# Splitting the first expert product of a two-layer mixture-of-experts kernel into high and low parts

## What was changed

`w1h` receives the weights of the first product rounded to the single-pass type fp32r (ScalarE, four blocks), and `w1s` is overwritten with what the rounding left (GpSimd, four blocks, ahead of the first send). ScalarE's copy of the transposed lines now writes fp32r as well, into the upper half of `hTh`; a new step of VectorE, `lines_low`, subtracts it from the bank in PSUM and writes the rest into `hTl`. The first product of a tile becomes three single-pass products that add up in one bank: high lines by high weights, high lines by low weights, low lines by high weights. TensorE waits for `lines_low` in place of `lines_stored`.

```diff
--- before.py
+++ after.py
@@ -147,6 +147,7 @@
         hTh = sb("hTh", [P, 4 * BLK], F32R)
         hTl = sb("hTl", [P, 4 * BLK], F32R)
         w1s = sb("w1s", [P, E * HID])
+        w1h = sb("w1h", [P, E * HID], F32R)
         w2s = sb("w2s", [P, E * CH, D])
         K = sb("K", [P, NG, L], F32R)
         Q = sb("Q", [P, NG, L], F32R)
@@ -193,7 +194,9 @@
         Vst = VH[:, 0:1024]
         hf = VH[:, 1024:2048].rearrange("p (u n) -> p u n", u=2)
         pbf = PB[:].rearrange("p a j n -> p (a j n)")
-        hTs = VH[:, 0:1024].rearrange("p (u n) -> p u n", u=2)
+        hTs = hTh[:, 2 * BLK:4 * BLK].rearrange("p (u n) -> p u n", u=2)
+        hTsl = hTl[:, 2 * BLK:4 * BLK].rearrange("p (u n) -> p u n", u=2)
+        w1l = w1s[:].bitcast(F32R)
         ys = pbf[:, 2048:3584].rearrange("p (u n) -> p u n", u=3)
         sqs = pbf[:, 3584:5120].rearrange("p (u n) -> p u n", u=3)
         rls = pbf[:, 5120:6144].rearrange("p (u n) -> p u n", u=2)
@@ -308,7 +311,7 @@
             "empty_ready", "emptied0", "emptied1", "emptied2", "emptied3", "tri_ready", "tri_step", "rows_ready", "rows_turned", "rows_stored",
             "lgs_done", "d2_ready", "ed2_ready", "both_ready", "rank_done", "dest_ready", "tw_ready",
             "sent0", "sent1", "sent2", "sent3", "line0", "line1", "line2", "line3", "line4", "line5",
-            "lines_turned", "lines_stored", "hidp_done", "rlp_done", "unitp_turned", "sqp_done", "yp_done", "yg_stored",
+            "w1_high", "w1_split", "lines_turned", "lines_stored", "lines_low", "hidp_done", "rlp_done", "unitp_turned", "sqp_done", "yp_done", "yg_stored",
             "scale_ready", "rows_early", "both_early", "tiles_ready", "early_step", "places_early",
             "weights_ready", "mix_step", "pool_mixed", "kept0", "kept1", "kept2", "back00", "back01", "back10", "back11", "back20", "back21", "back30", "back31", "mixed", 
             "act_filled", "act_taken", "max_filled", "max_taken", "pv_done", "acc_stored",
@@ -585,6 +588,11 @@
                 pl.tensor_tensor(lo[:], wq4[:, s], hi[:].bitcast(F32), ALU.subtract).then_inc(G_("wqk_split"), 1)
             for n in range(6):
                 residual_add(n)
+            pl.wait_ge(G_("w1_high"), 4)
+            for k in range(4):
+                c = slice(k * BLK, (k + 1) * BLK)
+                ins = pl.tensor_tensor(w1l[:, c], w1s[:, c], w1h[:, c].bitcast(F32), ALU.subtract)
+            ins.then_inc(G_("w1_split"), 1)
             send(0, 0)
             for n in range(6, NBLK):
                 residual_add(n)
@@ -850,6 +858,12 @@
                 w = min(TG, RT - TG * g) * P
                 act.activation(hTs[:, n % 2, 0:w], line_bank[:, 0:w], ACT.Copy).then_inc(G_("lines_stored"), 1)
 
+            def first_weights_high():
+                act.wait_ge(G_("w1_loaded"), 16)
+                for k in range(4):
+                    c = slice(k * BLK, (k + 1) * BLK)
+                    act.activation(w1h[:, c], w1s[:, c], ACT.Copy).then_inc(G_("w1_high"), 1)
+
             def result_out(f, b, g):
                 n = RGROUPS * sparse_index(f, b) + g
                 act.wait_ge(G_("yp_done"), 2 * n + 2)
@@ -891,6 +905,7 @@
             def experts_begin():
                 for n in range(NBLK - 1):
                     square_sums(n)
+                first_weights_high()
                 for u in range(2):
                     rows_out(0, 0, u)
                 square_sums(NBLK - 1)
@@ -1285,6 +1300,14 @@
                     else:
                         ins.then_inc(G_("mixed"), 1)
 
+            def lines_low(f, b, g):
+
+                n = RGROUPS * sparse_index(f, b) + g
+                dve.wait_ge(G_("lines_stored"), n + 1)
+                w = min(TG, RT - TG * g) * P
+                dve.tensor_tensor(hTsl[:, n % 2, 0:w], line_bank[:, 0:w], hTs[:, n % 2, 0:w].bitcast(F32), ALU.subtract
+                                  ).then_inc(G_("lines_low"), 1)
+
             def relu_pair(f, b, q):
                 n = PAIRS * sparse_index(f, b) + q
                 dve.wait_ge(G_("hidp_done"), n + 1)
@@ -1322,9 +1345,12 @@
                 batch_weights(0, 1)
 
             def experts(f):
+                lines_low(f, 0, 0)
                 for s in range(PAIRS * B):
                     b, q = divmod(s, PAIRS)
                     relu_pair(f, b, q)
+                    if q % 2 == 0 and s + 2 < PAIRS * B:
+                        lines_low(f, *divmod(s // 2 + 1, RGROUPS))
                     for route, k in routed_beside(f, s):
                         if k < 4:
                             if k == 0 and f == 0:
@@ -1643,7 +1669,7 @@
                 n = RGROUPS * sparse_index(f, b) + g
                 pe.wait_ge(G_(f"line{g}"), 16 * (sparse_index(f, b) + 1))
                 if n:
-                    pe.wait_ge(G_("lines_stored"), n)
+                    pe.wait_ge(G_("lines_low"), n)
                 for i in range(min(TG, RT - TG * g)):
                     r = TG * g + i
                     ins = pe.transpose(line_bank[:, i * P:(i + 1) * P], lines_in[b][:, r, :], ident)
@@ -1653,13 +1679,16 @@
 
                 n = PAIRS * sparse_index(f, b) + q
                 group = RGROUPS * sparse_index(f, b) + q // 2
-                pe.wait_ge(G_("lines_stored"), group + 1)
+                pe.wait_ge(G_("lines_low"), group + 1)
                 if n >= 2:
                     pe.wait_ge(G_("rlp_done"), n - 1)
                 for r in range(2 * q, min(RT, 2 * q + 2)):
-                    ins = pe.matmul(big[:, n % 2, r % 2 * HID:(r % 2 + 1) * HID],
-                                    hTs[:, group % 2, r % TG * P:(r % TG + 1) * P], w1s[:, ds(expert_at[b, r], HID)],
-                                    start=True, stop=True)
+                    units = big[:, n % 2, r % 2 * HID:(r % 2 + 1) * HID]
+                    high, low = (v[:, group % 2, r % TG * P:(r % TG + 1) * P] for v in (hTs, hTsl))
+                    wh, wl = (v[:, ds(expert_at[b, r], HID)] for v in (w1h, w1l))
+                    pe.matmul(units, high, wh, start=True, stop=False)
+                    pe.matmul(units, high, wl, start=False, stop=False)
+                    ins = pe.matmul(units, low, wh, start=False, stop=True)
                 ins.then_inc(G_("hidp_done"), 1)
 
             def units_turned(f, b, q):
@@ -1743,7 +1772,7 @@
                 batch_rank(0, 1)
                 for u in range(2):
                     turn_rows(0, 2, u)
-                pe.wait_ge(G_("w1_loaded"), 16)
+                pe.wait_ge(G_("w1_split"), 1)
                 pe.wait_ge(G_("w2_loaded"), 16)
 
             def routed_late(kk):
```

## What the kernel has to compute

```python
def _L0_ffn_ref(x, router_w, w1, w2):          # 8 experts, 128 -> 256 -> 128, top 2
    logits = jnp.einsum('btd,ed->bte', x, router_w)
    top_vals, top_idx = jax.lax.top_k(logits, K)
    top_w = jax.nn.softmax(top_vals, axis=-1)
    xf = x.reshape(N, Dd)
    h = jnp.einsum('nd,edh->enh', xf, w1)
    h = jnp.square(jax.nn.relu(h))
    y = jnp.einsum('enh,ehd->end', h, w2)
    ...                                        # the two chosen results of each row, weighted
x = x + _L0_ffn_ref(_layernorm(x, axis=-1), ...)
```

## The kernel as it stood

| | kernel before |
|---|---|
| time, median of 3 (lowest to highest) | 1417.49 us (1415.51 to 1420.57) |
| profiled execution: time, span | 1418.43 us, 1416.6 us |
| granted TensorE clock, mean | 0.854 of full |
| TensorE matmul busy | 1103.3 us (78%) |
| VectorE busy | 899.4 us (63%) |
| ScalarE busy | 756.7 us (53%) |
| GpSimd busy | 546.4 us (39%) |

### One profiled run, no edit

How to read it: one execution, slowest core, us unless ns; L and a number is a source line. 1 busy time by engine, 2 the same in 40 slices (tenths; PEclk the granted TensorE clock), 3 DMA queues, 4 the chain that set the end, 5 groups by cost and what they waited for, 6 DMA issues and landing times.

```text
span 1416.6 us, 24066 instructions
## 1 busy us (share of the span) xinstructions
PE 1103.3 (78%) x9003; PEld 639.3 (45%) x9003; DVE 899.4 (63%) x1868; ACT 756.7 (53%) x1482; POOL 546.4 (39%) x633
## 2 busy tenths in 40 slices
PE   2743657558799999999999999999999697656760
PEld 1443656457433434343334444444433356555660
DVE  7484232244578889989988889888899413323222
ACT  1021122123158888878877888888889442212220
POOL 2037344526455544332522433223320421444444
PEclk8665777779559999999999999999999757888886
DMA  4612123132100000000000000000000101322423
GB/s 146 204 36 73 49 88 99 60 93 56 31 23 9 1 2 1 1 1 2 1 2 1 1 2 1 2 2 1 2 1 1 49 31 32 103 73 78 110 59 109
DMA packets 74798, 57.92 MB, mean 41 GB/s; under 512 B 7603, under 2 KB 68150, under 8 KB 74550
## 3 DMA queue, kind: packets, MB, share of 16 engines
q1 hardware_dynamic: 66494, 39.60, 9.4%
q0 software_dynamic: 8192, 16.79, 3.9%
HBM read 27.73 MB, written 28.57 MB: 40 GB/s over the span
## 4 chain that ended last, share of the span: by engine, by line
PE 58%; DVE 16%; another core or an unknown queue 10%; issue 7%; ACT 4%; POOL 3%; DMA 1%; SPq 0%; POOLq 0%; DVEq 0%; ACTq 0%
PE acc L1863 15%; DVE mxp L1392 10%; PE six L1834 9%; PE six L1660 5%; PE misc L1834 5%; PE six L1671 3%; PE acc L1685 3%; PE six L1685 2%; ACT PB L970 2%; PE six L1649 1%; PE six L1581 1%; PE six L1847 1%; PE six L1800 1%; PE six L1597 1%
## 5 line engine op out<-in xcount | busy, mean ns | idle before, releaser
L1392 DVE TENSOR_REDUCE mxp<-six 128x2 f32<-128x1024 f32 x512 | 599.4, 1219 | 83.1 <-PE six L1847 78.1
L970 ACT ACTIVATE PB<-six 128x512 f32<-128x512 f32 x675 | 381.3, 598 | 100.0 <-PE six L1834 51.2
L1863 PE MATMUL acc<-PB,Vg 128*32 128x256 f32 x4096 | 341.2, 406 | 21.9 <-ACT SC L957 13.9
L1834 PE MATMUL six<-Q,K 32*128 32x512 f32 x675 | 280.5, 512 | 6.2 <-issue 6.1
L1847 PE MATMUL six<-K,Q 32*128 32x512 f32 x1024 | 265.1, 520 | 13.1 <-DVE mxp L1392 12.1
L1294 DVE TENSOR_SCALAR PB<-six 128x512 f32<-128x512 f32 x96 | 64.1, 669 | 315.2 <-PE six L1660 160.4
L970 ACT ACTIVATE PB<-misc 128x512 f32<-128x512 f32 x349 | 208.5, 597 | 49.8 <-PE six L1834 25.8
L867 ACT ACTIVATE PB<-six 128x512 f32<-128x512 f32 x96 | 55.7, 580 | 315.8 <-remote 191.6
L534 POOL DMA_INDIRECT xs<-hbs,dest x128 | 123.7, 966 | 160.3 <-DVE dest L1267 123.4
L1834 PE MATMUL misc<-Q,K 32*128 32x512 f32 x349 | 178.7, 512 | 6.2 <-ACT PB L970 5.4
L1834 PEld LDWEIGHTS six<-Q,K 32*128 32x128 f32 x675 | 111.7, 187 | 156.8 <-issue 82.3
(11 more groups left out here) (290 smaller groups left out, 1350.3 us busy)
## 6 DMA issues: line engine op xcount, KB each, us to landing
yd<-PB SPq DMA_DIRECT2D x40, 256.0 KB
xs<-turned SPq DMA_DIRECT2D x4, 1472.0 KB, 12.3
K<-xs SPq DMA_DIRECT2D x20, 256.0 KB
Q<-xs SPq DMA_DIRECT2D x20, 256.0 KB
x<-in_x SPq DMA_DIRECT2D x4, 512.0 KB, 6.5
SC<-in_w_om SPq DMA_DIRECT2D x1, 2048.0 KB, 12.3
xs<-hbs,dest POOLq DMA_INDIRECT x128
out<-x SPq DMA_DIRECT2D x8, 256.0 KB
```

Of the source, the lines that this page charges most:

```text
L970: act.activation(PB[:, s % 3, j, :], scores, ACT.Exp).then_inc(G_("act_taken"), 1)
L1392: dve.reduce_max(dst, taken_slot("max", s, i).rearrange("p (a n) -> p a n", a=2), AX.X).then_inc(G_("max_taken"), 1)
L1834: pe.matmul(bank, K[rows, G % NG, t * P:(t + 1) * P], Q[rows, G % NG, u * BLK:(u + 1) * BLK], start=True, stop=True).then_inc(G_("act_fill ...
L1863: ins = pe.matmul(acc[RB * j:RB * (j + 1), n], Vg[:, G % 2, t, j, :], PB[:, s % 3, j, n], start=(t == 0 and half == 0), stop=(t == TPB - 1 ...
```

## On the chip

The edit cost 0.84% of the run time.

| | before | changed kernel |
|---|---|---|
| time, median (lowest to highest) | 1417.49 us (1406.29 to 1420.98) | 1429.23 us (1418.27 to 1437.73) |
| ratio to before, 95% interval | | 1.0084 (1.0056 to 1.0113) |
| profiled execution: time, span | 1418.43, 1416.6 us | 1424.59, 1422.6 us |
| TensorE matmul busy | 1103.3 us | 1084.2 us |
| VectorE busy | 899.4 us | 933.4 us |

The account below looks back on a forecast made before the run. No single engine was held full: TensorE limits runs of pairs, GpSimd's indirect transfers the waits between. Of 20 to 25 us taken from TensorE about a third, 8 us, would reach the path: 1409 us, range 1397 to 1421.

Parts of the forecast that it names:

- The split of the weights falls into idle time: Before GpSimd's first send: four times 0.60 us on ScalarE and 1.3 us on GpSimd, within GpSimd's idle 7.61 us.
- The detour over ScalarE and VectorE just fits: Expert layers, group of two pairs: takes 4.8 us now; making the low lines fits into the 4.4 us left.
- 32 us of work: VectorE in the expert layers: 46 subtractions of 0.69 us each, on an engine busy a third of these stages.
- The six short products: A pair's first product on TensorE: 0.69 us in place of 0.87, if weight loads stay hidden.
- 17 us, nearer 25: TensorE's saving over 92 pairs at 0.18 us each; the higher figure counts the stretches at half clock.
- About 8 us: Gain on the path: a third or so of the 20 to 25 us taken from TensorE.
- The long waits: Between runs of pairs every engine waits until GpSimd's indirect transfers have moved lines: 18.46, 13.94 and 13.80 us.
- The strongest way to the other side: TensorE: six products take 0.9 us or more, later lines stall it 46 times 0.3 us: 1430 us; slower given 0.15.

## Afterwards

### Why the prediction was wrong

The prediction was 1409 us, faster; the kernel took 1429.23 us, 0.84% slower. The main cause: the extra subtractions that make the low parts (GpSimd's of the weights, once, and VectorE's of the lines, 48 times) cost more than the cheaper products save at the end. Without GpSimd's subtraction of the weights the ratio to the kernel before fell from 1.0084 to 1.0041, without VectorE's subtraction of the lines to 1.0014, without both to 0.9999 (0.9969 to 1.0029); the split of the weights alone, added to the kernel before, gave 1.0050. So three steps failed: both subtractions were put at nothing, and 8 us of gain were to reach the end.

1. "The split of the weights falls into idle time." This step failed. It falls into idle time of GpSimd and ScalarE, but beside the routing on VectorE, for which the first send waits: three small steps took 1.10, 1.32 and 1.37 us in place of 0.17, 0.17 and 0.36, 3.1 us together. The split alone measured 0.50% (0.15 to 0.86), about 7 us; added to the kernel with the single-pass products and no lines' subtraction it measured 1.7 us, inside the noise. Both agree with the 3.1 us, neither shows them. The routing products that follow ran at a granted clock of 0.50 in the changed kernel, 3.52 us in place of 1.90, but they took 3.51 without GpSimd's subtraction too, so that part is not GpSimd's.

2. "The detour over ScalarE and VectorE just fits": a group's next lines were to be copied by ScalarE and subtracted by VectorE before TensorE needs them. For TensorE this held: it waits for the low lines three times, 4.0 us in sum. The step failed for VectorE, which takes its work in order. Put early, the subtraction makes it stand before ScalarE's copy (74.3 us in sum, 23.1 of it at the start of a layer) ahead of the next layer norm's steps and the adding of results, and the next relu comes late. Nine pairs in the first layer, where VectorE has such work beside the pairs, took 24.9 us in place of 22.3 at full clock; nine pairs in the second layer, where it mostly has none, 19.8 in place of 19.1. Put one relu later, it made TensorE wait instead, ten times and 16.7 us in sum, and the ratio was 1.0136. Its 32 us of work (48 subtractions, counted as 46) were called off the path because VectorE is a third busy there; the average said nothing about the order. By the medians this is the larger of the two costs (1427.81 against 1421.97 us with the single-pass products, 5.8 us), but the intervals do not settle that.

3. The six short products were put at 0.69 us, 0.18 us less than before. Their starts lie 0.12 us apart, as the 0.23 us for 512 columns let expect, and with the sooner start behind the work ahead of them a pair of tiles saves 0.15 us at the high clock and 0.42 us at the low one, over 96 pairs some 17 us (an estimate from these medians and the clock of each pair in the trace of the kernel before). The forecast was 17 us, nearer 25. This step held.

4. "About 8 us" of it would reach the end. This step failed: the products alone gave 0.9999, and 4 us of gain or of loss are inside the interval, 8 us are not. With one product in place of three 28 us came off, for 59.7 us less of TensorE's records. At that rate the 17 to 19 us of the whole change would be worth 8 or 9 us. Why the products alone do not show that is open. Two things were not isolated: the late handoffs of the next point, which fall differently in each execution, and ScalarE's rounding of the weights, which the kernel with the products alone still has; there the routing products ran at the clock of 0.50 and the first send started 1.9 us later behind the same step of the routing than in the kernel before.

5. The long waits were taken for waits for lines that GpSimd's transfers had yet to move. In the traces of both kernels the waits of relu and square are for TensorE's own finished work; the longest on the kernel before's chain of waits, 18.46 us, ended 16.6 us after the transposes that were waited for. Of the handoffs from TensorE to those two steps in the kernel before (end of the product to start of the step, or from when the engine was free), 110 lie outside GpSimd's bursts, with a median of 0.04 us and one over 1 us; of the 82 with an indirect transfer within 1.3 us of the product's end, 42 are over 1 us, and the longest are 20.2 and 29.8 us. So work taken from TensorE inside a burst is likely worth little.

6. The strongest way to the other side was put at 1430 us, with short products paced by weight loads and later lines that stall TensorE at each group. The time is near the 1429.23 us measured, but by luck, for neither half is what happened: the short products follow each other at 0.12 us, and TensorE waits for the low lines three times and not 46.

How the delays travel to the end is not shown. In the one traced execution of each kernel the first relu of the second expert layer starts at 1184.66 us in the changed kernel, at 1182.31 with the split alone and at 1185.29 in the kernel before, so the delays of the first layer are not to be seen there. The changed kernel's 6 us more in these executions arise in the second layer, first relu to last (202.2 us against 195.7), but the kernel with the products alone took 202.8 us there, and it is no slower at its median. The ratios rest on six to fifteen executions of each kernel; the traces show the mechanisms at their places, and not the sum.

### What to carry to other kernels

Splitting the fp32 products of 256 columns into three single-pass ones each saved 0.15 us in the 2.2 us of a pair of tiles here, so it pays only where the low parts cost next to nothing: count every engine that has to make them, and what stands behind them in that engine's order, not its busy share. Idle time of GpSimd is not free while VectorE is on the path with two-input steps, or, as here, a cast. A step inserted between a copy and its reader has to be placed against both queues; moved later on one, it can stall the other. A pace is read from the start of the work ahead to the start of the work behind: the product's own first start had moved by 0.08 us.

### What the runs showed of the hardware

- While GpSimd issues indirect transfers, one each 1.26 us, increments from TensorE reach VectorE up to 20 us and ScalarE up to 30 us late in the kernel before, and in the changed kernel the later of two came first: the second product's (ended 1359.5 us) stands in the trace at 1363.71 us, the transposes' before it (ended 1358.7 us) at 1375.78 us. Outside bursts the handoff takes 0.04 us (median of 110). The Trainium skill, in "Perfetto Trace Analysis", section "Per-instruction lifecycle: what the profiler-reported window actually captures", says that the spreading of a semaphore update is not part of the time that the profile gives an instruction. The rows agree: the transposes are given 0.63 us, and the 17 us after them stand only as idle time of the engine that waits. No run here shows what holds the increments up.
- Single-pass products of 256 columns start 0.12 us apart at the high clock and 0.21 us at the low one (310.02, 310.23, 310.45 us in the changed kernel). Behind fp32 work the first takes 0.20 us, but it starts 0.08 us sooner than an fp32 product would (0.81 us behind the start of eight products in place of 0.89, 0.36 behind four transposes in place of 0.44); behind single-pass products of 512 columns it takes 0.12 us like the others.
- A GpSimd subtraction of 128x512 (1.24 us) holds up small VectorE steps by 0.93 to 1.15 us each, two-input ones and a cast, but not the searches beside them.
